# Weight scales from sums of squares on ScalarE in place of block maxima on VectorE, with two raw weight buffers

## The chip, the cores and the metric

The kernel runs on all 8 cores of one Trainium2 chip, each core with one of the eight batch entries and nothing sent between cores. The time is the device time of the slowest core, in microseconds. Of TensorE's clock the profile gives the granted share of full speed. Engines are named as in the profile: PE is TensorE (PEld its weight loads), DVE is VectorE, ACT is ScalarE, POOL is GpSimd, SP is SyncE, which issues most transfers.

## The reference

Four residual blocks on x (256 tokens of 256 features per core), with a context of 1601 tokens of 256 features. The change touches the first alone:

```python
ln_out = _ln(layernorm(x))                       # q, k, v, qx: fp8 round trip of ln_out / in_scale, times in_scale, times W
q, qx  = _ln(linear(ln_out, wq)), _ln(linear(ln_out, wqx))     # 8 groups, 2 heads each, 128 wide
k, v   = _ln(linear(ln_out, wk)), linear(ln_out, wv)           # one per group
kx, vx = _ln(context @ w_kx), context @ w_vx
core, xout = softmax(q k / sqrt(128)) v, softmax(qx kx / sqrt(128)) vx
x = x + (fp8(concat(core, xout) / smooth) @ wproj) * scales
```

The other blocks are a linear layer with the mean of eight factors, a linear attention with 16 heads over the context, and a feed-forward layer with ternary weights and the 102 largest of 1024 hidden values.

## The kernel before

Weights and operands of the first block's products are each split into two float16 parts (high and low), after a scaling that puts their largest magnitude near 2^14; three or two float16 products then stand for one float32 product. A **package** is what one group of heads needs: package p < 8 has 2048 columns of main weights (`wg[p]`: q, qx, k, v, then the two context parts, for both halves of the 256 features) and packages 2 to 9 have 1024 columns of output weights (`wp[p - 2]`). There are 10 packages. `load_package` (L367) loads one into the single float32 buffer `wraw`, after a wait that the package before has been split (`w_made`).

For each package VectorE works out one scale for each of three parts (weights with input scales, context weights, output weights). `block_maxima` (L1168) reduces magnitudes over blocks of 128 columns, multiplies the first twelve by the input scales and reduces again; `across` (L1143) takes the maximum over the 128 partitions by a transpose of 32 x 32 blocks, four small reductions, one more, a copy and four transposes back, all small instructions on VectorE with a `drain` between dependent ones. `package_scales` (L1188) makes from this the reciprocal scales (`rec`, `comb`) and the scales that undo them (`gsp`, `gv`, `cat_scale`, `proj_scale`). `split_weights` (L1205) writes the high parts (`ts`, L1122) and the low parts (L1217) into one of two float16 buffers `w16m`, `w16p`, in three pieces. Package 0 takes its maximum over partitions by a product with ones on TensorE, from line 1373 on.

The program has a prologue over 13 context tiles t of 128 tokens (features and key-value sums of the linear attention), in which package 1 is scaled at t = 4 and 5 and split at t = 6 to 8, and package 2 is reduced at t = 11. Then a loop over U = 0 to 40, written out by hand for every engine: G, r = divmod(U, 5) are the group and its unit. Unit r = 0 is the self-attention of the group (four score blocks, "the self unit"), r = 1 to 4 are two heads by two token tiles of cross attention over 1601 keys. In each unit TensorE makes the scores (`scores`, L839), VectorE the row maxima (`maxima`, L1234; L1239 for r = 0, L1241 else), ScalarE the exponentials (L602, L605) into `xp`, TensorE transposes them (`turn`, L864; L879), VectorE and ScalarE copy the result out (L1271, L561), and TensorE multiplies by the values. The items (`ITEMS`, L67) are pieces of the next group's projections, put between these by hand: TensorE makes one in a PSUM bank, ScalarE copies it out and frees the bank (`item`, L563). GpSimd normalises q and k rows (`normalise`, L414), makes low parts (L432) and rounds outputs (L439, L441).

VectorE's order in the loop: the unit's maxima, its share of the transposed copies, then at r = 0 `package_scales(G + 2)` and the first third of `split_weights(G + 2)`, at r = 4 `block_maxima(G + 3)` and `across`, then `probabilities` (normalising, which at r = 0 TensorE's transposes wait for), the other thirds of the split at r = 1 and 2, statistics of rows, quantising of outputs, and at r = 4 `accumulate` (L1293). `stay_busy` (L923) puts dummy products on TensorE where it would wait.

Of the kernel before, what the change touches and what calls it, by code (L numbers as in the profile page):

```python
# [45 lines left out]
TINY = 1e-30  # L46
LH, LD, LF = 16, 16, 64
# [57 lines left out]
def build(nc, x, ctx_t, mask, wg, wp, cols, rows, ident_in, gamma, beta, factors, w_small, wf, wsyn, wout, bv_rows, out):  # L105
    es = ExitStack()
    with es:
# [37 lines left out]
        fac_sb = sb("fac_sb", [P, KC, H])  # L145
# [3 lines left out]
        wblk = sb("wblk", [P, (WMAIN + WPROJ) // D])  # L149
        wmax, wscale = sb("wmax", [P, 4, 8]), sb("wscale", [P, 4, 8])  # L150
        wturn, wquad = sb("wturn", [P, 32]), sb("wquad", [32, 4])
        wall, wrow = sb("wall", [32, 1]), sb("wrow", [32, 32])
# [21 lines left out]
        wraw = sb("wraw", [P, WMAIN + WPROJ])  # L174
# [21 lines left out]
        fraw = sb("fraw", [P, 2, S])  # L196
# [3 lines left out]
        fsum = sb("fsum", [P, S])  # L200
# [18 lines left out]
        small_sb = wraw[:, 0:2 * KC * H].rearrange("p (m k h) -> p m k h", m=2, k=KC)  # L219
        gammav = wraw[:, 2 * KC * H:2 * KC * H + H]  # L220
        betav = wraw[:, 2 * KC * H + H:2 * KC * H + 2 * H]
        ffn_bias_rows, bo_rows = [wraw[:, 2 * KC * H + n * H:2 * KC * H + (n + 1) * H] for n in (2, 3)]
# [31 lines left out]
        bd_in, mask_in, syn_in, fac_in, raw_in, out_sent = sem("bd_in"), sem("mask_in"), sem("syn_in"), sem("fac_in"), sem("raw_in"), sem("out_sent")  # L254
# [17 lines left out]

        nat_in, var_ready, norm_ready = sem("nat_in"), sem("var_ready"), sem("norm_ready")
# [71 lines left out]

        def weight_parts(j, p):

            parts = []
            if p < NG:
                raw_, w_ = [a.rearrange("p (k n) -> p k n", k=KC) for a in (wraw[:, 0:WMAIN], w16m[j][:, 0, :])]  # L350
# [8 lines left out]
            if p >= 2:  # L359
                parts.append((wraw[:, WMAIN:], rec[:, j, 2:3], w16p[j][:, 0, :], w16p[j][:, 1, :]))  # L360
# [5 lines left out]
        def _(sp_):  # L366
            def load_package(p):  # L367

                if p:
                    sp_.wait_ge(w_made, p)  # L370
                if p < NG:
                    sp_.dma_start(wraw[:, 0:WMAIN], wg[p]).then_inc(raw_in, 16)
                if p >= 2:
                    sp_.dma_start(wraw[:, WMAIN:], wp[p - 2]).then_inc(raw_in, 16)
# [18 lines left out]
            sp_.dma_start(wraw[:, 2 * KC * H + 2 * H:2 * KC * H + 4 * H], rows[:, 0:2 * H]).then_inc(late_in, 16)  # L393
# [11 lines left out]
        def _(pool):  # L405
# [28 lines left out]
            def round_outputs():  # L434
# [4 lines left out]
                pool.tensor_tensor(fsum[:], fbf[:, k % 2, :], fm[:, k % 2, :], ALU.add)  # L439
# [117 lines left out]
        def _(act):  # L557
# [5 lines left out]
            def item(n, G, slot=0):  # L563
# [30 lines left out]
                if n in LAST_OF_BATCH:  # L594
                    act.drain().then_inc(nat_in, 1)
# [1060 lines left out]
```

## Time and profile before

| | us |
|---|---|
| median of 3 runs | 665.77 (664.67 to 666.27) |
| the profiled execution | 665.74 |
| its span, slowest core (core 1) | 663.9 |
| spans of the 8 cores | 653.7 to 663.9 |
| TensorE busy on core 1 | 564.0 (85%) |
| VectorE busy | 493.7 (74%) |
| ScalarE busy | 358.3 (54%) |
| GpSimd busy | 293.6 (44%) |

The busy times are sums over stages that have different limits: the prologue runs to about 110 us, the loop to about 525 us, the tail to the end. The span runs from the first to the last instruction of a core; 1.8 us lie outside it.

### The profile page before, as it was taken

To read this page: it belongs to the slowest core of one execution; us is meant where nothing else is said; L and a number is where in the kernel's file an instruction comes from. 1 tells how busy PE (TensorE), PEld (TensorE's weight loads), DVE (VectorE), ACT (ScalarE), POOL (GpSimd) and SP (SyncE) were. 2 spreads that over 40 slices of the span, in tenths; PEclk is the share of its full clock that TensorE was granted. 3 is DMA by queue.
4 is the path that set the end of the run, shared out by engine and by line. 5 is a ranking of instruction groups with operands and counts; after the bars stand their busy time and mean duration, and the time that the engine had idled before them with its cause. 6 is when DMAs were issued, how large, how long until landed. Compare 5 with 4: busy or idle time off the path is not lost.

```text
span 663.9 us, 10584 instructions; the slowest of 8 cores (653.7 to 663.9 us)
## 1 busy us (share of the span) xinstructions
PE 564.0 (85%) x3384; PEld 416.6 (63%) x3384; DVE 493.7 (74%) x1329; ACT 358.3 (54%) x683; POOL 293.6 (44%) x365
## 2 busy tenths in 40 slices
PE   1989997988898898898899999999989797877435
PEld 0457776566676676686677877787777675522122
DVE  4778836799889889879986887774686826479566
ACT  2563443558548546646835754774686464345520
POOL 2000434177257347445626624754471817234450
PEclk9999997999999999999988888888899998799959
DMA  7001020030020002003003001000453000000000
GB/s 227 1 20 46 1 96 0 1 96 1 1 76 21 1 7 90 1 2 95 2 1 96 1 1 33 0 2 5 126 134 127 0 1 1 0 0 1 1 0 16
DMA packets 5750, 22.14 MB, mean 33 GB/s; under 512 B 1216, under 2 KB 2368, under 8 KB 4288
## 3 DMA queue, kind: packets, MB, share of 16 engines
q1 hardware_dynamic: 5168, 20.88, 10.6%
q10 hardware_dynamic: 528, 0.59, 0.3%
q8 instruction: 27, 0.44, 0.3%
q14 instruction: 27, 0.22, 0.1%
HBM read 21.21 MB, written 0.26 MB: 32 GB/s over the span
## 4 chain that ended last, share of the span: by engine, by line
PE 35%; DVE 21%; issue 17%; POOLq 9%; DVEq 8%; POOL 3%; ACT 3%; ACTq 2%; DMA 1%; SPq 0%
PE pS L785 9%; PE pM L785 8%; PE pO L785 6%; PE pT L879 3%; DVEq L1242 3%; PE pT L980 3%; PE pS L995 2%; DVE wblk L1172 2%; DVE w16m L1217 2%; DVE diag L1122 1%; DVE bnst_k L1228 1%; ACTq L608 1%; ACT xp L605 1%; DVE fm L1122 1%; POOLq L533 1%
## 5 line engine op out<-in xcount | busy, mean ns | idle before, releaser
L785 PE MATMUL pO<-pT_cross,v 128*128 128x256 f32 (+3 forms) x442 | 102.9, 389 | 0.0
L785 PEld LDWEIGHTS pO<-pT_cross,v 128*128 128x128 f32 (+1 forms) x442 | 83.3, 204 | 10.4
L561 ACT ACTIVATE nat<-pM,gsp 128x256 f32<-128x256 f32 x82 | 36.4, 464 | 97.2 <-PE pM L785 95.4
L879 PE MATMUL pT<-ident,xp 128*128 128x128 f32 (+1 forms) x480 | 69.7, 287 | 11.5 <-DVE xp L1122 7.5
L785 PE MATMUL pS<-kx,qk 128*128 128x512 f16 (+1 forms) x384 | 75.7, 350 | 3.4 <-POOL kx L432 2.2
L605 ACT ACTIVATE xp<-pS,nmx,expscale 128x1601 f32<-128x1601 f32 x32 | 54.1, 1690 | 28.3 <-DVE nmx L1122 28.3
L879 PEld LDWEIGHTS pT<-ident,xp 128*128 128x128 f32 (+1 forms) x480 | 58.0, 147 | 15.5 <-DVE xp L1122 9.0
L1241 DVE TENSOR_REDUCE mx<-pS 128x1 f32<-128x1601 f32 x32 | 58.1, 1817 | 11.3 <-PE pS L785 11.0
L785 PEld LDWEIGHTS pS<-kx,qk 128*128 128x128 f16 x384 | 36.5, 102 | 43.6 <-issue 17.2
L785 PE MATMUL pM<-w16m,ctx_space 128*128 128x256 f16 (+1 forms) x456 | 60.4, 284 | 0.5
L929 PE MATMUL pS<-bd_sb,ident 128*128 128x512 f32 x88 | 45.1, 639 | 13.7 <-DVEq L1571 11.3
L420 POOL TENSOR_TENSOR vare_n<-mv_q,eps_col 128x10 f32<-128x10 f32 x8 | 1.7, 209 | 118.5 <-DVE mv_q L1231 118.5
L785 PEld LDWEIGHTS pM<-w16m,ctx_space 128*128 128x128 f16 (+1 forms) x456 | 45.1, 103 | 7.5 <-issue 1.1
L439 POOL TENSOR_TENSOR fsum<-fbf,fm 128x256 f32<-128x256 bf16 x32 | 21.4, 668 | 63.7 <-DVE fm L1123 62.4
L561 ACT ACTIVATE pT_cross<-pT 128x512 f32<-128x512 f32 (+1 forms) x96 | 43.4, 487 | 9.0 <-PE pT L879 3.8
L425 POOL TENSOR_TENSOR nat<-nat,rstd_n 128x1280 f32<-128x1280 f32 (+2 forms) x24 | 44.2, 1843 | 3.8 <-issue 0.5
L929 PEld LDWEIGHTS pS<-bd_sb,ident 128*128 128x128 f32 x88 | 16.0, 199 | 39.0 <-DVEq L1571 22.1
L432 POOL TENSOR_TENSOR kx<-stage,kx 128x512 f16<-128x512 f32 (+1 forms) x32 | 33.1, 1043 | 16.1 <-ACTq L593 15.0
L422 POOL TENSOR_TENSOR rstd_n<-vare_n,half_col 128x10 f32<-128x10 f32 (+2 forms) x24 | 38.4, 1601 | 3.7 <-issue 0.4
L432 POOL TENSOR_TENSOR qk<-stage,qk 128x512 f16<-128x512 f32 (+1 forms) x24 | 23.9, 996 | 36.1 <-ACTq L593 36.1
L763 ACT ACTIVATE pT_cross<-xp,bound 128x1024 bf16<-128x1024 f32 x23 | 26.5, 1151 | 24.8 <-POOLq L474 19.7
L589 ACT ACTIVATE stage<-pS,ln 128x512 f32<-128x512 f32 x30 | 23.4, 780 | 13.1 <-PE pS L834 10.5
(269 smaller groups left out, 1236.2 us busy)
## 6 DMA issues: line engine op xcount, KB each, us to landing
wraw<-wg SPq DMA_DIRECT2D x8, 1024.0 KB, 6.1
wraw<-wp SPq DMA_DIRECT2D x8, 512.0 KB, 7.3
nat<-factors SPq DMA_DIRECT2D x1, 2048.0 KB, 8.9
nat<-ctx_t SPq DMA_DIRECT2D x2, 800.5 KB, 9.9
w16m<-wsyn SPq DMA_DIRECT2D x1, 1024.0 KB, 5.4
w16m<-wout SPq DMA_DIRECT2D x1, 1024.0 KB, 8.9
stage<-w_small ACTq DMA_DIRECT2D x1, 512.0 KB, 5.4
wraw<-w_small SPq DMA_DIRECT2D x2, 256.0 KB, 10.6
```

Source lines behind the costliest of these rows:

```text
L422: pool.tensor_tensor(rstd_n[:, 0:n], vare_n[:, 0:n], half_col[:, 0:n], ALU.pow)
L425: pool.tensor_tensor(rows_, rows_, rstd_n[:, 0:n].unsqueeze(2).to_broadcast([P, n, D]), ALU.mult).then_inc(norm_ready, 1)
L432: pool.tensor_tensor(o[1], stage[:, k % 2, 0:w], o[0], ALU.subtract).then_inc(lo_made, 1)
L439: pool.tensor_tensor(fsum[:], fbf[:, k % 2, :], fm[:, k % 2, :], ALU.add)
L561: return act.activation(o, i, ACT.Copy, scale=scale)
L589: act.activation(stage[:, k % 2, 0:w], bank[:, 0:w], ACT.Identity, bias=ln16[:, 4 + c:5 + c], scale=ln16[:, c:c + 1]).then_inc(free, 1)
L605: i = act.activation(xp[:, b, 0:T], pS_all[:, 0:T], ACT.Exp, bias=nmx[:, b, 0:1], scale=expscale[:, 1:2], accum_out=rsum[:, b, 0:1])
L763: act.activation(compared[0], zw[:, 0, :], ACT.Sign, bias=bound[:], scale=-1.0, accum_out=count[:, 0:1])
L785: i = pe.matmul(o, a, b, start=first and n == 0, stop=last and n == len(pairs) - 1, skip_group_check=lax)
L879: i = pe.transpose(pT[c % 2][0:m, (t - lo) * P:(t - lo) * P + P], xp[:, b, at:at + m], ident[:])
L929: pe.matmul(pS[:, 3, :] if bank is None else bank, ident[:], bd_sb[:, 1, :], start=True, stop=True)
L1241: dve.tensor_reduce(mx[:, b, 0:1], pS_all[:, 0:T], AX.X, ALU.max)
```

## The change

It does four things. (1) For packages 1 to 9 the scale comes no longer from the largest magnitude but from the root of the sum of squares, which is at least as large: ScalarE squares and sums along each partition (`weight_squares`), TensorE sums over partitions with a product with ones (`sum_squares`, into bank 2 of `pS`), VectorE takes the root by halving the exponent bits (`weight_root`). Package 0 keeps its maxima. (2) There are two `wraw` buffers; a load waits for the split before last, and package 1's load for nothing. (3) To make room, `fraw` becomes `xn`, `fsum` the first half of `xT_space`, `fac_sb` lies in raw buffer 1, and ScalarE's squared values go as bfloat16 to `b_syn_rows`, a buffer that is loaded only after the last group. (4) Its description also says "self unit normalised first and then the split"; the lines of the loop that order `split_weights` and `probabilities` are the last lines below.

```diff
+HALF_BIAS = 127 << 22
...
-        wraw = sb("wraw", [P, WMAIN + WPROJ])
+        wraw = [sb(f"wraw{j}", [P, WMAIN + WPROJ]) for j in range(2)]
...
-        fraw = sb("fraw", [P, 2, S])
+        fraw = xn
...
-        fsum = sb("fsum", [P, S])
+        fsum = xT_space[:, 0:S]
...
+        fac_sb = wraw[1][:, 0:KC * H].rearrange("p (k h) -> p k h", k=KC)
+        wdump = b_syn_rows[:].bitcast(BF16)
...
             def load_package(p):
-                if p:
-                    sp_.wait_ge(w_made, p)
+                if p >= 2:
+                    sp_.wait_ge(w_made, p - 1)
...
+            def weight_squares(p, cols):
+                act.wait_ge(raw_in[p % 2], 16 * raw_loads(p))
+                if 0 in cols and p > 1:
+                    act.wait_ge(squares_full, p - 1)
+                main = wraw[p % 2][:, 0:WMAIN].rearrange("p (k n) -> p k n", k=KC)
+                for c in cols:
+                    if c < 2 and p < NG:
+                        part = [main[:, :, 0:6 * D], main[:, :, 6 * D:8 * D]][c]
+                        lo, hi = [(0, 6 * KC * D), (WPROJ, KC * 6 * D)][c]
+                        act.activation(wdump[:, lo:hi].rearrange("p (k n) -> p k n", k=KC), part, ACT.Square,
+                                       scale=max_in[:, 0:1] if c == 0 else 1.0, accum_out=wsquares[:, c:c + 1])
+                    if c == 2 and p >= 2:
+                        act.activation(wdump[:, 0:WPROJ], wraw[p % 2][:, WMAIN:], ACT.Square, accum_out=wsquares[:, 2:3])
+                i = act.drain()
+                if 2 in cols:
+                    i.then_inc(squares_ready, 1)
...
+                if t in (3, 4):
+                    weight_squares(1, [[0], [1, 2]][t - 3])
+                if t in (8, 9):
+                    weight_squares(2, [[0], [1, 2]][t - 8])
...
+                if r in (1, 2) and G + 3 < PACKAGES:
+                    weight_squares(G + 3, [[0], [1, 2]][r - 1])
...
+            def sum_squares(p, sums):
+                pe.wait_ge(squares_ready, p)
+                pe.matmul(sums, ones[:], wsquares[:], start=True, stop=True).then_inc(squares_full, 1)
...
+                        if c == 2 and u == 1:
+                            pe.wait_ge(wtop_ready, G + 2)
...
+                if u == 0:
+                    sum_squares(G + 2, pS[:, 2, 0:3])
...
+                if t == 5:
+                    sum_squares(1, pS[:, 2, 0:3])
...
+            def weight_root(p, sums):
+                dve.wait_ge(squares_full, p)
+                ts(wtop[:], sums, TINY, ALU.max).then_inc(wtop_ready, 1)
+                dve.drain()
+                ts(wroot[:].bitcast(U32), wtop[:].bitcast(U32), 1, ALU.logical_shift_right)
+                dve.drain()
+                ts(wroot[:].bitcast(U32), wroot[:].bitcast(U32), HALF_BIAS, ALU.add)
+                dve.drain()
...
-                if t == 4:
-                    block_maxima(1, 4)
-                    across()
                 if t == 5:
-                    package_scales(1, 4)
+                    weight_root(1, pS[:, 2, 0:3])
+                    package_scales(1)
                     statistics(0)
...
-                if t == 11:
-                    block_maxima(2, 5)
-                    across()
...
                 if U < STEPS:
                     maxima(U)
+                if r == 0 and G < NG:
+                    weight_root(G + 2, pS[:, 2, 0:3])
                 if turns:
                     take_turned(U - 1, 0)
                 quantise(U, 0)
                 if r == 0 and G < NG:
-                    package_scales(G + 2, G + 5)
-                if r == 4 and G + 3 < PACKAGES:
-                    block_maxima(G + 3, G + 6)
-                    across()
+                    package_scales(G + 2)
                 if r == 0 and G < NG:
                     split_weights(G + 2, 0)
                 if U == 2:
```

## Rows read from the trace of the kernel before

**Rows 1.** Cores: span, mean granted clock.
```profile
core 1: 663.9 us, clock 0.924
core 2: 656.0 us, clock 0.970
```

**Rows 2.** Stages, core 1: us; PE, PEld, DVE, ACT, POOL busy (x); clock, DMA, GB/s.
```profile
44.00:98.00 54.00, 52.10 (x366) 39.70 (x363) 37.55 (x128) 21.55 (x44) 14.37 (x10) 1.00 0.16 50
208.60:262.50 53.90, 47.38 (x339) 37.63 (x338) 47.58 (x139) 33.27 (x68) 28.45 (x28) 1.00 0.10 30
330.00:485.00 155.00, 152.54 (x930) 119.65 (x928) 113.29 (x353) 88.52 (x180) 77.94 (x72) 0.81 0.12 33
```

**Rows 3.** The same, core 4.
```profile
240.00:390.00 150.00, 148.34 (x899) 118.26 (x898) 118.32 (x356) 91.07 (x184) 82.35 (x77) 0.81 0.09 33
```

**Rows 4.** Timeline, VectorE, core 1, one seam: start us, us, instruction.
```profile
208.56 3.34 DVE L1172 TENSOR_REDUCE wblk<-wraw 128x24 f32<-128x3072 f32 x1
...
214.83 0.85 DVE L1156 STREAM_TRANSPOSE wscale<-wrow 32x32 f32<-32x32 f32 x4
...
217.47 1.21 DVE L1239 TENSOR_REDUCE mx<-pS 128x4 f32<-128x1024 f32 x1
```

**Rows 5.** Timeline, TensorE, the same seam; in brackets idle time, releaser.
```profile
213.15 1.47 PE L785 MATMUL pS<-qk 128*128 128x256 f16 x12
...
227.65 1.09 PE L879 MATMUL pT<-ident,xp 128*128 128x128 f32 x8 [1.92 <-DVE xp L1122]
```

**Rows 6.** Timeline, VectorE, core 3: first maximum of three groups.
```profile
326.17 1.21 DVE L1239 TENSOR_REDUCE mx<-pS 128x4 f32<-128x1024 f32 x1
...
379.84 1.21 DVE L1239 TENSOR_REDUCE mx<-pS 128x4 f32<-128x1024 f32 x1
...
430.86 1.23 DVE L1239 TENSOR_REDUCE mx<-pS 128x4 f32<-128x1024 f32 x1 [0.78 <-PE pS L785]
```

**Rows 7.** The same, core 1.
```profile
325.09 1.21 DVE L1239 TENSOR_REDUCE mx<-pS 128x4 f32<-128x1024 f32 x1
...
380.44 1.22 DVE L1239 TENSOR_REDUCE mx<-pS 128x4 f32<-128x1024 f32 x1
...
435.61 1.23 DVE L1239 TENSOR_REDUCE mx<-pS 128x4 f32<-128x1024 f32 x1 [1.22 <-PE pS L785]
```

**Rows 8.** Timeline, core 1, end of the prologue: TensorE, VectorE, TensorE.
```profile
101.41 0.82 PE L785 MATMUL pO<-pT_cross,ctx_space 128*65 128x256 f16 x6
...
105.61 0.48 DVE L1410 SCALAR_TENSOR_TENSOR pT_cross<-pO,lscale,bvv 65x256 f32<-65x256 f32 x1
...
106.69 2.78 PE L995 MATMUL pS<-pT_cross 65*128 65x34 f32 x16 [1.89 <-DVE pT_cross L1122]
```

**Rows 9.** Groups of instructions, core 1: count | busy us, mean ns | idle before.
```profile
L605 ACT ACTIVATE xp<-pS,nmx,expscale 128x1601 f32<-128x1601 f32 x32 | 54.1, 1690 | 28.3 <-DVE nmx L1122 28.3
...
L561 ACT ACT_TABLE_LOAD x1 | 1.3, 1283 | 9.0 <-issue 9.0
...
L661 ACT ACTIVATE pT_cross<-stage 128x512 f32<-128x512 f32 x2 | 1.2, 614 | 0.0
...
L661 ACT ACTIVATION_READ_ACCUMULATOR pT_cross<-stage 128x1 f32 x2 | 0.4, 188 | 0.0
...
L952 PE MATMUL pM<-lsquares,ones 128*128 128x2 f32 x2 | 0.6, 349 | 11.9 <-ACTq L662 11.9
...
L1122 DVE TENSOR_SCALAR wtop<-wscale 128x3 f32<-128x3 f32 x10 | 2.4, 238 | 0.1
...
L1177 DVE TENSOR_TENSOR wblk<-wblk,colv x8: 173/840/948, 29.6 to 375.4; 128x12 f32<-128x12 f32 x8
```

**Rows 10.** Timeline, ScalarE, core 1, after unit r = 1.
```profile
237.61 0.48 ACT L561 ACTIVATE nat<-pM,gsp 128x256 f32<-128x256 f32 x1 [2.59 <-PE pM L785]
```

**Rows 11.** DMA issues with us to landing; timeline of TensorE's start.
```profile
bd_sb<-wf ACTq DMA_DIRECT2D x8, 8.0 KB, 8.4
...
17.84 7.59 PE L929 MATMUL pS<-bd_sb,ident 128*128 128x512 f32 x12
```

More of the change, by code:

```diff
@@ L144, in build @@
         mask_sb = sb("mask_sb", [P, TT])
-        fac_sb = sb("fac_sb", [P, KC, H])
         kvbd = sb("kvbd", [P, LH // 2, 2 * VW])
-        wblk = sb("wblk", [P, (WMAIN + WPROJ) // D])
+        wblk = sb("wblk", [P, WMAIN // D])
         wmax, wscale = sb("wmax", [P, 4, 8]), sb("wscale", [P, 4, 8])
-        wturn, wquad = sb("wturn", [P, 32]), sb("wquad", [32, 4])
-        wall, wrow = sb("wall", [32, 1]), sb("wrow", [32, 32])
+        max_in, wsquares, wroot = sb("max_in", [P, 1]), sb("wsquares", [P, 3]), sb("wroot", [P, 3])
         wtop = sb("wtop", [P, 3])
@@ L253, in build @@
         ctx_in = [sem(f"ctx_in{k}") for k in range(KC)]
-        bd_in, mask_in, syn_in, fac_in, raw_in, out_sent = sem("bd_in"), sem("mask_in"), sem("syn_in"), sem("fac_in"), sem("raw_in"), sem("out_sent")
+        bd_in, mask_in, syn_in, fac_in, out_sent = sem("bd_in"), sem("mask_in"), sem("syn_in"), sem("fac_in"), sem("out_sent")
+        raw_in = [sem(f"raw{j}_in") for j in range(2)]
         NEARLY, NLATE = 3, 7
@@ L344, in finished_at, with raw_loads @@
             return [(g, h) for g, h, part, after in outputs_at(U) if part not in (HALF[0], TILE[0]) and after == late]
+        def raw_loads(p):
+            return sum((q < NG) + (q >= 2) for q in range(p % 2, p + 1, 2))
         def weight_parts(j, p):
@@ L349, in weight_parts @@
             if p < NG:
-                raw_, w_ = [a.rearrange("p (k n) -> p k n", k=KC) for a in (wraw[:, 0:WMAIN], w16m[j][:, 0, :])]
+                raw_, w_ = [a.rearrange("p (k n) -> p k n", k=KC) for a in (wraw[j][:, 0:WMAIN], w16m[j][:, 0, :])]
                 wl_ = w16m[j][:, 1, :].rearrange("p (k n) -> p k n", k=KC)
@@ L492, in _ @@
             pool.memset(kvbd[:], 0.0)
+            pool.memset(wsquares[:], 0.0)
             pool.memset(wmax[:], 0.0)
@@ L1141, in apply_x @@
                 dve.drain()
-            def across():
+            def weight_root(p, sums):
+                dve.wait_ge(squares_full, p)
+                ts(wtop[:], sums, TINY, ALU.max).then_inc(wtop_ready, 1)
                 dve.drain()
-                dve.transpose(wturn[:], wmax[:].rearrange("p k c -> p (k c)"))
+                ts(wroot[:].bitcast(U32), wtop[:].bitcast(U32), 1, ALU.logical_shift_right)
                 dve.drain()
-                for q in range(4):
-                    dve.tensor_reduce(wquad[:, q:q + 1], wturn[32 * q:32 * q + 32, :], AX.X, ALU.max)
+                ts(wroot[:].bitcast(U32), wroot[:].bitcast(U32), HALF_BIAS, ALU.add)
@@ L1168, in block_maxima @@
[L1168 to L1172 removed]
+            def block_maxima():
+                dve.wait_ge(raw_in[0], 16)
+                dve.tensor_reduce(wblk[:], wraw[0][:, 0:WMAIN].rearrange("p (b n) -> p b n", n=D), AX.X, ALU.max,
@@ L1181, in block_maxima @@
-                if p >= 2:
-                    dve.tensor_reduce(wmax[:, k % 4, 2:3], wblk[:, WMAIN // D:], AX.X, ALU.max)
-            def raw_loads(p):
-                return sum((q < NG) + (q >= 2) for q in range(p + 1))
-            def package_scales(p, k):
-                j = p % 2
-                scales(k, 3, TOP, winv[:], rec[:, j, :])
+                byk = wblk[:].rearrange("p (k b) -> p k b", k=KC)
+                dve.tensor_tensor(byk[:, :, 0:6], byk[:, :, 0:6], col["in_blocks"].rearrange("p (k b) -> p k b", k=KC), ALU.mult)
```

57 lines of the change are left out of this document (22 added, 35 removed).

## The prediction

> **What bounds the kernel now.** I read the cores first [rows 1]: the time is that of the slowest core, and the eight fall into two kinds. Core 1, the slowest, has a mean granted clock of 0.924 and ends 7.9 us after core 2, at 0.970; cores 0, 4 and 5 are like core 1, the other three like core 2. Then the table by stage of core 1 [rows 2]. From 44 to 98 us TensorE is busy 52.1 of 54 us: the prologue is its own. In a loop group at clock 1.00 (208.6 to 262.5) TensorE is busy 47.4 of 53.9 and VectorE 47.6; with the gaps of some 80 ns between VectorE's dependent instructions VectorE has almost no room left. From 330 to 485 us the clock is 0.81 and TensorE is busy 152.5 of 155: there it is the bound, whatever VectorE does. Core 4 shows the same stretch at another place, 240 to 390 [rows 3].
>
> Last the timeline of VectorE at the seam of two groups [rows 4]. In unit r = 4 (U % 5) the weight maxima run from 208.56 to the end of the four transposes at 215.68: 3.34 us of reduction over 3072 columns, then some 3.8 us of small steps, 7.1 in all. TensorE's scores of the next unit are issued from 213.15 [rows 5] and over by 214.6, but their maximum starts at 217.47.
>
> **What the two states are worth.** The trace holds the experiment already. Core 3 keeps clock 1.00 through the loop. With the long reduction its first maximum of a group comes 53.67 us after the last (326.17 to 379.84); packages 8 and 9 have only 1024 columns to reduce and no three small steps, by the code, so some 3 us less, and the next distance is 51.02 (379.84 to 430.86), with VectorE idle 0.78 us, waiting for TensorE [rows 6]. So the first 2.65 us count and the rest of the 7.1 us turns into waiting. On core 1 at 0.81 the same two distances are 55.35 and 55.17 [rows 7]: worth 0.2 us.
>
> **The change, part by part.** The sum is made against the profiled execution, 665.74 us (span 663.9 and 1.8 around it); the median shown is 665.77, so the two are the same.
>
> (a) *Package 2's maxima leave the prologue* (t = 11). TensorE's product for the last value tile is over at 102.23; VectorE, behind the block, takes it up at 105.61, and TensorE idles 1.89 us before its key-value product [rows 8]. VectorE's last statistics follow, and on them GpSimd's third normalisation. Without the block all these start 3.4 us earlier. Bounds: 0 and -7.3 (the whole stretch); I take -3.2, this distance less the 0.2 of a semaphore's way. Package 1's block at t = 4 stands where TensorE hardly idles: 0.
>
> (b) *ScalarE's squares.* 1536 columns cost just under the 1.69 us of a 1601-column exponential, 512 cost 0.61, and 1024 on the line between them 1.1, each with an accumulator read of 0.19 [rows 9]: 1.9 us after unit r = 1, 2.1 after r = 2. In the loop ScalarE sits idle 2.59 us at the end of r = 1, waiting for TensorE [rows 10], and as long at the end of r = 2; both squares fit: 0, with some 0.5 us to spare. In the prologue package 2's first square stands ahead of tile 9's two Relus and of the copy of item 12; TensorE's next item waits about 0.5 us for that bank. The bf16 dump goes to a buffer that is loaded only after the last group. The kernel has a single table load, of 1.3 us, and Square, Copy and Exp all run after it [rows 9], so Square brings none.
>
> (c) *The sum over partitions on TensorE*: a [128 x 128] by [128 x 3] f32 product like the one of rows 9 (two instructions, from start to end about 0.56 us cold, 0.45 warm). Nothing waits for it but VectorE's weight_root, and that stands behind a 1.2 us maximum. Where TensorE is the bound it counts in full: 0.45 in the prologue (t = 5; with (b) +0.95), 0.55 at 0.81 in each of the groups G = 5 and 6, +1.1. At clock 1.00 VectorE sets the seam and it is hidden in TensorE's 1.92 us of waiting for the normalised self unit [rows 5]. The wait that the second scores get at bank 2 is for weight_root's first instruction, right behind the maximum that the scores' own s_free wait already stands on: 0.
>
> (d) *weight_root on VectorE*: two further three-column operations (0.24 us each with their gap; the clamp only moves) [rows 9]. They stand between the maximum and the split, which TensorE waits for: +0.4 for r = 0 of G = 0 to 4 at 1.00 and of G = 7: +2.4. Bounds 0.2 and 0.8, if PSUM or the semaphore takes longer.
>
> (e) *Block maxima and across leave r = 4.* Four seams at clock 1.00 (G = 0 to 3): 4 x -2.65 = -10.6. Bounds: -1 each, if another stall between VectorE and GpSimd takes the place (the 12-element product of the maxima takes 0.17 us at best and 0.84 in the middle [rows 9]), and -6.5 each, all that TensorE idles in a group. G = 4 at 0.81: -0.2. G = 5 to 6 remove the short block: VectorE waited behind it already, 0.
>
> (f) *Two raw buffers.* Load 1 no longer waits for the split of package 0, later loads wait for the split before last. The reduction, the first reader, never sat idle for its load before (its start in rows 4 follows VectorE's own work without a gap), so this opens time that nobody was short of: 0. Package 1 now joins the opening burst, 1 MB behind the bias and mask on SP's queue; the small wf transfers on the other queue land in 8.4 us and TensorE's first dummies, at 17.84, need them [rows 11]. I take 0, bounds 0 and +3. Reusing xn, xT_space and raw buffer 1 for fraw, fsum and fac_sb adds no wait: their earlier readers are past, and their later writers come after the loop.
>
> (g) *The self unit normalised first*: the few words name it, but in the diff the split of r = 0 still stands ahead of probabilities. I count 0. If the order did change, most of TensorE's 1.92 us per group would be on offer.
>
> Sum: -3.2 + 0.95 + 1.1 + 2.4 - 10.6 - 0.2 = -9.55, so 656.2 us.
>
> **The rivals.** *More time at 0.81 (17%).* After the change TensorE is busy 47.8 of some 51.4 us at clock 1.00, 93% in place of 88%. A group at 0.81 then costs 55.9 (55.35 + 0.55) against 51.45: 4.45 us for each further group that falls in the low stretch. One or two more: 660.7 to 665.1. For it: the low stretch exists on two pairs of cores. Against: both low stretches are about as long (150 us and more), at places 90 us apart, and half the cores never had one. *Low clock through the loop (7%), the slower end.* It decides from about three further groups on (656.2 + 3 x 4.45 = 669.6); with all four 674.0, and what VectorE saves is worth nothing. The Trainium skill (TensorE: Matmul & The Clock Gate, the note on the peak-current limiter in Part 1) has dense matmuls on three cores of a die bring the whole die to 13/16 of the clock for as long as the load lasts; by that rule 674 would be the outcome. The trace agrees only in the level, 0.81: it holds two cores of a die, and not throughout.
>
> *ScalarE overhangs (10%).* If the squares end 0.4 us past each gap, the item copies and so TensorE's banks come late: 0.8 us in each of eight groups, 662.6. *No low clock on the slowest core (7%).* From core 2's 656.0: -3.2 + 0.95, five seams -13.25, weight_root 8 x 0.4: 643.7, and 1.8 around it, 645.5. *VectorE's room also unties later units (7%)*, about 1 us per group more: 648.
>
> **How the numbers follow.** The forecast has 52%, with a range of its own of 652 to 660. 646 to 665 leaves out the slower case and most of the case without low clock. About 0.3% (2 us) can be told from no change, so faster is below 663.8: the forecast, the two faster rivals, and two thirds of the first and third rival, 0.85; slower, 0.06; the rest 0.09.
>
> **What would show it.** Right: no wblk reduction after 30 us; at a seam at clock 1.00 VectorE idle 3 to 4 us in r = 4, the maximum of r = 0 waiting for TensorE; seams some 51.4 us apart at 1.00 and 55 to 56 at 0.81; Square rows inside ScalarE's gaps; TensorE still waiting about a microsecond for xp in r = 0. Wrong: more than 200 us at 0.81 on the slowest core; TensorE waiting for ScalarE's copies in r = 2 and 3; the first dummies of TensorE starting after 18 us.

## The result and the profile after

Ratio of the changed kernel to the one before: **0.987, 95% interval 0.9845 to 0.9896**, so 1.3% faster, about 657.4 us against 666.0. (The median of all four executions of the changed kernel, 661.4, holds two in which a pair of cores had a granted clock of 0.90 and took some 10 us longer; the ratio leaves them out.) The profiled execution took 656.99 us. The forecast was 656.2, with a range of 646 to 665.

The cores, with their mean granted clock; they now differ little, where [rows 1] had 656 and 664:

```profile
core 3: 650.8 us, clock 0.944
core 7: 655.2 us, clock 0.941
```

The stages of core 7, the slowest (columns as in [rows 2]):

```profile
46.00:98.00 52.00, 49.96 (x352) 38.15 (x350) 33.45 (x115) 25.38 (x51) 14.40 (x10) 1.00 0.16 62
214.46:266.72 52.26, 47.38 (x340) 37.84 (x339) 42.26 (x123) 36.09 (x74) 28.44 (x27) 1.00 0.08 31
330.00:485.00 155.00, 139.75 (x995) 112.02 (x996) 117.63 (x337) 102.13 (x207) 87.94 (x82) 0.99 0.11 33
525.00:600.00 75.00, 66.44 (x215) 36.63 (x214) 46.53 (x67) 34.00 (x49) 29.93 (x66) 0.77 0.00 1
```

Against [rows 2]: VectorE's work in a group fell from 47.6 to 42.3 us, TensorE's stayed at 47.4, and the group is 1.6 us shorter. The stretch from 330 to 485 us has its clock back (0.81 before). The last row is a surprise: the low clock now stands behind the loop, from about 525 us on, on all eight cores.

One seam on VectorE and then on TensorE (timeline, core 7), which answers to [rows 4, 5]:

```profile
258.00 1.82 DVE L1267 TENSOR_REDUCE mx<-pS 128x1 f32<-128x1601 f32 x1
...
261.99 0.16 DVE L1276 RECIPROCAL rinv<-rsum 128x1 f32<-128x1 f32 x1 [1.28 <-ACTq L634]
...
264.98 0.88 DVE L1323 SCALAR_TENSOR_TENSOR xres<-pM,proj_scale,xres 128x256 f32<-128x256 f32 x2 [2.07 <-PE pM L817]
266.72 1.23 DVE L1265 TENSOR_REDUCE mx<-pS 128x4 f32<-128x1024 f32 x1 [0.87 <-PE pS L817]
268.03 0.74 DVE L1165 TENSOR_SCALAR nmx<-mx,expscale 128x4 f32<-128x4 f32 x1
...
268.92 0.47 DVE L1165 TENSOR_SCALAR wroot<-wtop 128x3 uint32<-128x3 uint32 x1
269.46 0.17 DVE L1165 TENSOR_SCALAR wroot<-wroot 128x3 uint32<-128x3 uint32 x1
...
272.16 1.68 DVE L1165 TENSOR_SCALAR w16m<-wraw,comb 128x256 f16<-128x256 f32 x3
...
279.26 1.82 DVE L1267 TENSOR_REDUCE mx<-pS 128x1 f32<-128x1601 f32 x1
```

```profile
266.52 0.28 PE L874 MATMUL pS<-wsquares,ones 128*128 128x3 f32 x2
...
278.14 1.09 PE L920 MATMUL pT<-ident,xp 128*128 128x128 f32 x8 [1.45 <-DVE xp L1165]
```

In r=4 (258.00 to 266.72) VectorE now idles three times, 4.2 us together, and waits for TensorE at the end. In r=0 (266.72 to 279.26) it has no wait at all: 12.5 us of work, and TensorE waits 1.45 for its xp, as it did before (1.92 in [rows 5]).

ScalarE's squares (timeline of ScalarE, core 7, r=1 and r=2):

```profile
285.39 1.57 ACT L615 ACTIVATE b_syn_rows<-wraw,max_in 128x1536 bf16<-128x1536 f32 x1
286.86 0.20 ACT L615 ACTIVATION_READ_ACCUMULATOR b_syn_rows<-wraw,max_in 128x1 f32 x1
288.10 0.47 ACT L569 ACTIVATE nat<-pM,gsp 128x256 f32<-128x256 f32 x1 [1.04 <-PE pM L817]
...
297.70 0.63 ACT L615 ACTIVATE b_syn_rows<-wraw 128x512 bf16<-128x512 f32 x1
...
298.31 1.05 ACT L618 ACTIVATE b_syn_rows<-wraw 128x1024 bf16<-128x1024 f32 x1
...
300.40 0.47 ACT L569 ACTIVATE nat<-pM,gsp 128x256 f32<-128x256 f32 x1 [0.95 <-PE pM L817]
```

They sit in the gaps foreseen [rows 10], with 1.04 and 0.95 us of them left; each square is followed by a read of its sum, 0.20 us.

**Three lengths used below.** I cut every core's span in three: from the first dummy products of TensorE to the maximum of U = 0 (the *prologue*), from there to the maximum of r=0 of the last group (the *loop*: seven distances like those of [rows 6]), and from there to the last instruction of VectorE (the *tail*). At a clock of 1.00:

| | prologue | loop, mean of cores | its seven distances |
|---|---|---|---|
| before (cores 2, 3, 6, 7) | 94.6 | 367.4 | 50.9, 53.9, 53.8, 53.8, 53.7, 51.0, 50.4 |
| after (all 8) | 91.6 | 362.7 | 50.2, 52.2, 52.2, 52.2, 52.4, 53.2, 50.2 |

So the change itself is worth 3.0 + 4.7 = 7.7 us where the clock does not interfere. What the profiles' slowest cores add to that: core 1 before needed 378.0 for its loop, 10.5 more than cores at 1.00, and 171.3 for its tail; core 7 after needs 363.2 and 178.3. Loop -14.8, tail +7.0, prologue -3.0, first dummies +2.05 later (17.84 and 19.89): -8.75, which is the difference of the two executions.

### The profile page after: what moved, and what is told of

Its sections match the earlier page's. It is cut to its first block, busy times and chain, and to the rows that moved or that the text cites. A ratio compares the mean times of both kernels' runs of the same rounds, so it can differ in the third digit from the quotient of the medians.

```text
span 655.2 us, 10521 instructions; the slowest of 8 cores (650.8 to 655.2 us)
## 1 busy us (share of the span) xinstructions
PE 554.8 (85%) x3402; PEld 405.4 (62%) x3402; DVE 460.6 (70%) x1211; ACT 379.9 (58%) x727; POOL 293.3 (45%) x366
## 4 chain that ended last, share of the span: by engine, by line
PE 28%; issue 19%; DVE 19%; POOLq 10%; DVEq 8%; ACT 8%; POOL 4%; ACTq 4%; DMA 2%
PE pS L817 7%; PE pM L817 7%; PE pO L817 4%; DVEq L1268 4%; ACT xp L631 3%; PE pT L1021 3%; PE pS L1036 3%; PE pT L920 2%; DVE w16m L1243 2%; ACTq L634 2%; DVE w16m L1165 2%; DVEq L1241 2%; DVE bnst_k L1254 2%; DMA bd_sb<-wf 2%; POOLq L447 1%
## 5 line engine op out<-in xcount | busy, mean ns | idle before, releaser
L817 PE MATMUL pO<-pT_cross,v 128*128 128x256 f32 (+3 forms) x442 | 95.7, 369 | 0.0
L817 PEld LDWEIGHTS pO<-pT_cross,v 128*128 128x128 f32 (+1 forms) x442 | 78.2, 192 | 8.6
L920 PE MATMUL pT<-ident,xp 128*128 128x128 f32 (+1 forms) x480 | 66.5, 278 | 13.5 <-DVE xp L1165 8.2
L817 PE MATMUL pS<-kx,qk 128*128 128x512 f16 (+1 forms) x384 | 72.1, 338 | 6.0 <-POOL kx L439 4.8
L920 PEld LDWEIGHTS pT<-ident,xp 128*128 128x128 f32 (+1 forms) x480 | 55.1, 143 | 17.8 <-DVE xp L1165 9.8
L970 PE MATMUL pS<-bd_sb,ident 128*128 128x512 f32 x88 | 54.4, 757 | 7.8 <-DVEq L1592 5.7
L817 PE MATMUL pM<-w16m,ctx_space 128*128 128x256 f16 (+1 forms) x456 | 56.7, 273 | 0.6 <-ACT stage L597 0.3
L446 POOL TENSOR_TENSOR xT_space<-fbf,fm 128x256 f32<-128x256 bf16 x32 | 21.4, 668 | 61.0 <-DVE fm L1166 59.7
L970 PEld LDWEIGHTS pS<-bd_sb,ident 128*128 128x128 f32 x88 | 18.9, 233 | 38.8 <-DVEq L1592 18.4
L1276 DVE RECIPROCAL rinv<-rsum 128x1 f32<-128x1 f32 (+1 forms) x40 | 6.5, 162 | 34.2 <-ACTq L634 34.2
```

The costliest lines, as they stand in the source:

```text
L446: pool.tensor_tensor(fsum, fbf[:, k % 2, :], fm[:, k % 2, :], ALU.add)
L817: i = pe.matmul(o, a, b, start=first and n == 0, stop=last and n == len(pairs) - 1, skip_group_check=lax)
L920: i = pe.transpose(pT[c % 2][0:m, (t - lo) * P:(t - lo) * P + P], xp[:, b, at:at + m], ident[:])
L970: pe.matmul(pS[:, 3, :] if bank is None else bank, ident[:], bd_sb[:, 1, :], start=True, stop=True)
```

## The experiments

Twelve runs: three of unaltered kernels, eight edits and one edit once more. All but e10 have a ratio to runs of the kernel before on their own chip. The changed kernel was repeated on the chip of e0 to e2, e4 and e8 to e10, but not on that of e3, e5, e6 and e7 (kernel before 661.2 us) nor on that of e11 (664.7). There the comparison with it rests mostly on the distances, which repeat within 0.1 us from the third group on. Prologue, loop, distances (means over the eight cores) and rows are of each run's own profile; in the loop all of them had a clock of 1.00, short drops apart.

### The changed kernel again, and the kernel before again

No edit. e0_after_again and e9_after_third are the changed kernel, e10_before_again the kernel before.

> The changed kernel once more, unaltered, as the measure for the others of this chip. In its first profile no core had a granted clock of 0.81 in the loop over the units, and all eight cores had it from about 523 us to the end, where the stretch from the maximum of r=0 of the last package to the end took 176.3 to 178.5 us against 170.3 to 172.5 before. Theory A, the low clock is something that the chip hands out per execution, to a pair of cores or to all, whatever the kernel: this profile shows 0.81 elsewhere than the first did, and where the tail stands at 1.00 it takes about 171 us. Theory B, the changed kernel brings the low clock into the tail itself: the tail again stands at 0.81 on all cores and takes 176 to 178. Either way, where the clock is 1.00 the distances between the maxima of r=0 of successive packages are again 52.2 (5 us more or less nowhere), and the ratio to the kernel before is between 0.984 and 0.990.

> The changed kernel unaltered, a third time, beside the variant with the later packages' scales in r=4, so that the two can be compared on one chip: ratio to before between 0.986 and 0.991, distances 49.8 to 51.3, 51.6 to 52.4, 52.2, 52.2, 52.4, 53.2, 50.2. Of the clock: in one profile of it all cores had 0.81 in the tail, in the next six of eight, with 176 to 178 us for the tail against 170 to 172.5 on the cores at 1.00. Theory A, the low clock is handed out per execution and core whatever the kernel: some cores of this profile have the tail at 1.00 and take 170 to 172.5. Theory B, it belongs to the changed kernel: at least six cores at 0.81 again.

> The kernel before, unaltered, with a profile of its own: where does the clock of 0.81 stand? In the profile that the prediction read, it stood on cores 0 and 1 from about 329 to 487 us and on cores 4 and 5 from 235 to 393 us, and on no core in the tail. Theory A, its place is a matter of the execution and not of the kernel: here it stands elsewhere or on other cores, or in the tail. Theory B, it belongs to the work of the kernel before: pairs of cores again in the loop, for about 157 us each. Where the clock is 1.00 the distances are again 53.8 (51.0 for the first, 51.0 and 50.4 for the last two).

Ratios 0.9883 (0.9844 to 0.9922) and 0.9871 (0.9843 to 0.9899). Loops 362.8 and 363.1. In the first of the two profiles six of eight cores have 0.81 in the tail (all but 4 and 5), in the second four (2, 3, 6 and 7). Stages of the first, core 0 and then core 4:

```profile
530.00:600.00 70.00, 61.55 (x179) 32.41 (x178) 45.90 (x63) 30.56 (x45) 29.19 (x67) 0.77 0.00 1
```

```profile
530.00:600.00 70.00, 54.80 (x175) 28.93 (x174) 52.31 (x71) 33.43 (x50) 32.19 (x80) 0.95 0.00 1
```

Core 0's tail takes 177.7 us and core 4's 170.2: the low clock costs some 7 there. And the kernel before, on core 0 of its new profile:

```profile
330.00:485.00 155.00, 139.78 (x1003) 111.53 (x1002) 127.26 (x379) 96.47 (x194) 84.36 (x78) 1.00 0.13 43
545.00:600.00 55.00, 48.00 (x138) 25.63 (x137) 35.70 (x43) 23.22 (x35) 25.07 (x52) 0.75 0.00 1
```

This execution of the kernel before, 666.33 us, has no low clock in the loop on any core (367.5 in the mean, as at 1.00 in the first profile) and 0.81 in the tail on all eight (176 to 181 us). So **the place of the low clock differs between executions of one kernel**: theory A in all three. It costs 5 to 10.5 us where it falls, and the two executions of the kernel before, with it in the loop (665.74) and in the tail (666.33), come out alike. No profile of the changed kernel has it in the loop; that it cannot stand there is not shown.

### The removals alone

From the kernel before (e1_remove_only); package_scales of packages 1 to 9 uses package 0's maxima with a raised floor, and piece 0 of a split waits for its load:

```diff
-                if t == 4:
-                    block_maxima(1, 4)
-                    across()
...
-                if t == 11:
-                    block_maxima(2, 5)
-                    across()
...
-                if r == 4 and G + 3 < PACKAGES:
-                    block_maxima(G + 3, G + 6)
-                    across()
```

> The kernel before with the block maxima and the transposes across of packages 1 to 9 left out and nothing in their place (their scales come from package 0, so the weights are scaled otherwise than in the reference); one raw buffer as before. It is the change with its removals alone. Theory A, my reading of the changed kernel's trace: the removal is worth 2.8 us at each r=4 and the whole of it stays, so the distance between maxima of r=0 falls from 53.8 to 51.0 at a clock of 1.00, against the 52.2 of the changed kernel, the 1.2 to 1.35 between them being the root and its shifted waits in r=0. Prologue 3 us earlier than before, loop 11 us shorter, time about -2.1% against before where the clock is alike (0.979). Rival B, that the maximum of r=4 was only partly on the path and another wait of r=0 gives part of it back whatever stands there: the distance stays at 52.0 or more and the ratio at 0.986. Rival C, one raw buffer now comes late (its load is issued only after the split of the package before): the splits wait for it, and the distance grows above 53.

Ratio 0.9821 (0.9777 to 0.9864). Prologue 90.9 (-3.7), loop 358.4 (-9.1), distances 48.5, 52.0, 51.9, 51.9, 51.8, 51.9, 50.4. Theory A asked for 51.0 and is wrong; **rival B is right**: 2.8 us are saved in r=4 and 0.95 given back in r=0. Rival C falls: with one raw buffer no distance but that of the group before last grew. Where the 0.95 goes, the rows of VectorE and GpSimd tell. First the kernel before, core 3 (timeline; VectorE, then GpSimd):

```profile
275.30 0.74 DVE L1122 TENSOR_SCALAR comb<-colv,rec 128x12 f32<-128x12 f32 x1
...
277.41 0.74 DVE L1122 TENSOR_SCALAR w16m<-wraw,comb 128x256 f16<-128x256 f32 x3
```

```profile
274.86 1.54 POOL L432 TENSOR_TENSOR kx<-stage,kx 128x512 f16<-128x512 f32 x2 [0.16 <-issue]
```

Then the removals alone, core 4:

```profile
262.67 1.23 DVE L1241 TENSOR_REDUCE mx<-pS 128x4 f32<-128x1024 f32 x1 [0.87 <-PE pS L785]
263.97 0.73 DVE L1122 TENSOR_SCALAR nmx<-mx,expscale 128x4 f32<-128x4 f32 x1
...
267.31 1.90 DVE L1122 TENSOR_SCALAR w16m<-wraw,comb 128x256 f16<-128x256 f32 x3
```

```profile
267.94 1.58 POOL L432 TENSOR_TENSOR kx<-stage,kx 128x512 f16<-128x512 f32 x2 [0.16 <-issue]
```

Before, GpSimd's additions to kx ended at 276.40, a microsecond ahead of the split's first three products, which took 0.74. With VectorE earlier they coincide, and the same three take 1.90 (1.68 in the changed kernel, beside GpSimd's 271.97 to 273.55). The 12-element product comb, which used to be caught (0.74), takes 0.23 now, and nmx, which used to take 0.23, takes 0.73. In short, 1.16 and 0.50 longer against 0.51 shorter; smaller differences bring the sum to the 0.95. Such a stall is hardly idle time in the profile: it makes the instruction itself longer. The Trainium skill (SBUF — State Buffer, Who interferes with whom) has VectorE in its two-port modes and GpSimd take one pair of ports for a whole instruction, whoever issues first, while the other stands; the rows agree, down to a four-element nmx of the changed kernel (core 7) that takes 0.74 and ends at 268.77, where GpSimd's addition of 267.57 ends (1.16 long).

### Parts of what was added

e3_no_squares: the squares are left out, the column of sums is a constant.

```diff
-            pool.memset(wsquares[:], 0.0)
+            pool.memset(wsquares[:], 1e7)
...
-                    if c < 2 and p < NG:
+                    if c < 0 and p < NG:
...
-                    if c == 2 and p >= 2:
+                    if c < 0 and p >= 2:
```

> The changed kernel without ScalarE's squares and their reads (the column of squares is a constant, so packages 1 to 9 are scaled otherwise than in the reference); TensorE's sum, VectorE's root and the two buffers stay. Theory A: the squares (3.4 us of ScalarE's work in each group, in front of which it used to wait 2.60 us for TensorE, of which 1.04 and 0.95 are left) lie in idle time, so the distance between maxima of r=0 stays at 52.2 at a clock of 1.00 and the time at the changed kernel's within 0.3%; the prologue comes at most 0.5 us earlier. Rival B: the squares push ScalarE's later copies and exponentials, and are what gives back the missing gain: distance 51.3 or less and a time 1% below the changed kernel's.

Loop 363.0, distances as in the changed kernel; prologue 91.2 (-0.4). Theory A: the squares are free in the loop. (Ratio 0.9905, 0.9881 to 0.9928, on a chip where the kernel before took 661.2; the interval overlaps the changed kernel's, and nothing is gained.)

e6_no_root: shift and addition left out.

```diff
-                ts(wtop[:], sums, TINY, ALU.max).then_inc(wtop_ready, 1)
-                dve.drain()
-                ts(wroot[:].bitcast(U32), wtop[:].bitcast(U32), 1, ALU.logical_shift_right)
-                dve.drain()
-                ts(wroot[:].bitcast(U32), wroot[:].bitcast(U32), HALF_BIAS, ALU.add)
+                ts(wroot[:], sums, TINY, ALU.max).then_inc(wtop_ready, 1)
                 dve.drain()
```

> The changed kernel without the shift and the addition of the root (the sum of squares itself goes into the scale of packages 1 to 9, so these are scaled otherwise than in the reference). The maximum against TINY, which reads the sum, stays. Against the kernel with the removals alone, whose distance was 51.9 at a clock of 1.00, the changed kernel's 52.2 is 0.3 longer. Theory A, the two operations and their drains are this 0.3: distance 51.7 to 51.9 and the time about 0.3% below the changed kernel's at most. Rival B, the 0.3 is TensorE's wait for the sum and the stall of VectorE in nmx beside GpSimd, and the two operations are hidden: distance stays at 52.2.

Loop 360.2 (-2.7), distances 49.5, 52.5, 52.1, 52.0, 52.0, 52.1, 50.0, ratio 0.9867 (0.984 to 0.9895), where e3, with the loop of the changed kernel, has 0.9905 on the same chip. Theory A for the middle groups (51.9 to 52.2 by core, against 52.2); and the distance before last falls by 1.1, from 53.2. The two operations are 0.2 to 0.4 in a middle group, and leaving them out is worth 2.7 in all. Of the 1.1 of that one group, 0.3 lies in r=0 and 0.7 in r=3, where no instruction of the root stands. There the distance between the two maxima is 8.73 without the root and 9.45 with it, on all eight cores. First without it (core 4, both engines in order of time):

```profile
411.12 0.23 DVE L1166 TENSOR_SCALAR fm<-fm 128x256 bf16<-128x256 bf16 x1
...
411.32 0.67 POOL L439 TENSOR_TENSOR qk<-stage,qk 128x256 f16<-128x256 f32 x1 [0.66 <-ACTq L601]
```

Then the changed kernel, core 4:

```profile
413.88 0.67 POOL L439 TENSOR_TENSOR qk<-stage,qk 128x256 f16<-128x256 f32 x1 [0.66 <-ACTq L601]
...
414.04 0.60 DVE L1166 TENSOR_SCALAR fm<-fm 128x256 bf16<-128x256 bf16 x1 [0.43 <-issue]
```

Without the root VectorE's product goes first and takes 0.23. In the changed kernel it comes late (0.43 idle) and takes 0.60, beside GpSimd's addition. So 0.7 of the 2.7 is not the root's own work but one more meeting of the two engines. Up to there the rows of this unit agree within 0.02 us in both kernels; what turns the order is not known.

e2_late_load: package 1's load waits for the split of package 0.

```diff
-                if p >= 2:
-                    sp_.wait_ge(w_made, p - 1)
+                if p:
+                    sp_.wait_ge(w_made, max(p - 1, 1))
```

> The changed kernel with the load of package 1 held back until the split of package 0 is made, as it was before the change; the second buffer stays. It undoes the opening burst of transfers alone. Theory A, from the starts of the first dummy matrix products (17.8 to 21.1 us after, 17.8 before on core 1): the burst delays the opening by 0.5 to 1 us on average, so the start comes back by as much and the time by 0.1% or less. Rival B, the burst is the unexplained part of the gain lost: first dummies 2 us or more earlier on the slowest cores and the time 0.3% shorter. Rival C, the second buffer lets package 1 be ready early and this loses it: the split of package 1 at the key products waits, start unchanged, end of the prologue 1 us later.

Ratio 0.988 (0.9831 to 0.9929), loop 363.0, prologue 91.5: rivals B and C fall. First dummies at 19.1 us in the mean of cores. The ten profiles with the early load have 19.0 to 20.2, in the mean 19.8, the other four (two of the kernel before, e1 and this one) 19.1 to 19.8, in the mean 19.4. If the burst costs anything it is 0.4 us, and less than the scatter.

### The order of r=0, and the scales in r=4

e5_self_first does what the change's few words say and its diff does not:

```diff
-                if r == 0 and G < NG:
-                    split_weights(G + 2, 0)
...
                 if U < STEPS:
                     probabilities(U)
+                if r == 0 and G < NG:
+                    split_weights(G + 2, 0)
```

> The changed kernel with the split of package G+2 moved behind the probabilities of r=0 (the reciprocals of the sums and the four scaled tiles xp), which today come after it. In the changed kernel TensorE waits 1.45 us for xp in r=0, while the split's first three products take 1.68 us together beside GpSimd's additions to kx (271.97 to 273.55 on core 7) against 0.74 in the kernel before, where GpSimd had ended 0.9 us earlier. Theory A: VectorE's fast copies into f16 stand while GpSimd works, so behind xp, at about 274.4, they take 0.74 again, this pays for VectorE's wait of 0.9 for the exponentials, and TensorE has xp 3 us earlier: its wait of 1.45 goes, and the distance falls from 52.2 to 51.2 or less. Rival B, the path runs over VectorE, whose maximum of r=1 comes last whatever the order: TensorE's wait only moves to the scores or the copies of r=1, distance 52.0 or more. Rival C, the 1.68 is not GpSimd's doing but comes with the place behind the scales: it stays at 1.6 behind xp, and the distance grows by 0.8.

Ratio 0.9949 (0.9922 to 0.9976), loop 365.7: slower than the changed kernel (362.7 to 363.1) by the loop. Distances 54.2, 52.3, 52.2, 52.2, 52.3, 53.2, 49.3. VectorE and then GpSimd of core 0:

```profile
272.16 1.22 DVE L1265 TENSOR_REDUCE mx<-pS 128x4 f32<-128x1024 f32 x1 [0.87 <-PE pS L817]
...
278.46 0.18 DVE L1276 RECIPROCAL rinv<-rsum 128x4 f32<-128x4 f32 x1 [0.94 <-ACTq L634]
...
279.80 0.73 DVE L1165 TENSOR_SCALAR w16m<-wraw,comb 128x256 f16<-128x256 f32 x3
...
284.65 1.82 DVE L1267 TENSOR_REDUCE mx<-pS 128x1 f32<-128x1601 f32 x1
```

```profile
277.40 1.54 POOL L439 TENSOR_TENSOR kx<-stage,kx 128x512 f16<-128x512 f32 x2 [0.16 <-issue]
```

The split, now behind GpSimd's end at 278.94, takes 0.73 again: rival C falls, and the stall is GpSimd's doing. But the 0.95 saved is the 0.94 that VectorE waits for the exponentials, and the maximum of r=1 comes 12.5 us after that of r=0 as before. TensorE's wait for xp is gone and worth nothing: **rival B, VectorE sets r=0**. In group 0 the exponentials are late: VectorE waits 1.3 to 3.3 us for them by core, with the split behind that wait, and the first distance is 4.0 longer (54.2 against 50.2).

e4_scales_in_r4: sum_squares, weight_root and package_scales of package G + 3 in r=4 (package 2 at U = 0).

```diff
-                if r == 0 and G < NG:
-                    weight_root(G + 2, pS[:, 2, 0:3])
+                if U == 0:
+                    weight_root(2, pS[:, 2, 0:3])
...
-                if r == 0 and G < NG:
-                    package_scales(G + 2)
+                if U == 0:
+                    package_scales(2)
...
                 if r == 4 and 1 <= G < NG - 1:
                     accumulate(G - 1)
+                if r == 4 and G + 3 < PACKAGES:
+                    weight_root(G + 3, pS[:, 2, 0:3])
+                    package_scales(G + 3)
```

> The changed kernel with the sum of squares, the root and the package scales of package G+3 moved from r=0 of the next package into r=4, where VectorE stands idle for 1.28, 2.07 and 0.87 us. The split stays at r=0. Theory A: VectorE has room there for the root (1.0 us) and the scales (about 2 us), so r=0 loses 3 us of VectorE's work of which about half was on the path (TensorE waits 1.45 us for xp there), and r=4 gains at most 0.5: distance 50.6 to 51.0 at a clock of 1.00 against 52.2, and a ratio to before of 0.976 to 0.981. Rival B, VectorE's idle time in r=4 lies behind waits that its next work has anyway, so what is put there moves the copy of p or the maximum of the next unit: distance 52 or more and the ratio that of the changed kernel, 0.987.

Ratio 0.9832 (0.9786 to 0.9879), loop 360.0, distances 50.9, 52.9, 51.9, 51.9, 52.0, 50.6, 49.9. The mechanism of r=0 is as theory A has it (3.2 us less there), but r=4 gets 2.9 longer, not 0.5: in the middle groups rival B, 0.3 gained. VectorE's row of r=4 and r=0 on core 0:

```profile
262.74 0.87 DVE L1326 SCALAR_TENSOR_TENSOR xres<-pM,proj_scale,xres 128x256 f32<-128x256 f32 x2 [2.25 <-PE pM L817]
263.53 0.15 DVE L1168 TENSOR_SCALAR wtop<-pS 128x3 f32<-128x3 f32 x1
...
265.73 1.24 DVE L1168 TENSOR_SCALAR cat_scale<-inv_smooth,gv 128x2 f32<-128x2 f32 x2
...
267.16 1.22 DVE L1268 TENSOR_REDUCE mx<-pS 128x4 f32<-128x1024 f32 x1
```

The scales stand behind accumulate, after VectorE's two idle stretches and not in them; 3.6 us follow where only 0.87 was free, two 2-column products stalled beside GpSimd (1.24) among them. The gain is in the last two groups: 50.6 and 49.9 against 53.2 and 50.2. In their r=4 stand packages 8 and 9, of which only one scale is made beside the reciprocal, and r=4 grows by 0.9 there instead of 2.9.

e7_r4_and_self_first puts both edits together.

> The kernel with the scales in r=4 (distances 51.8 in the middle, 50.6 and 49.9 behind it, ratio 0.983) with the split behind the probabilities of r=0 as well. There VectorE is free at about 269.3 and the exponentials of r=0 end at about 270.5, so it waits 1.2 for them; the split's first products, 1.64 beside GpSimd's additions, fall to 0.74, and TensorE's wait for xp (0.98) goes. Theory A: distance 50.8 to 51.2 in the middle and a ratio of 0.976 to 0.980. Rival B, VectorE sets the path of r=0 and the wait of 1.2 is only half paid: distance 51.9 to 52.3, ratio 0.983 to 0.986.

Ratio 0.996 (0.9937 to 0.9982), loop 367.5, distances 53.7, 54.9, 52.7, 52.7, 52.8, 51.4, 49.3: rival B and worse. The maximum of r=1 came 10.1 us after that of r=0, against 9.3 with the scales in r=4 alone: the wait for the exponentials, 1.80 us against 0.94 in e5, is not paid for.

e8_late_packages_in_r4 is e4 with `G <= 2` in place of `U == 0` and `2 <= G` added to the condition in r=4.

> The changed kernel with the sum, the root and the package scales in r=4 for packages 5 to 9 alone; packages 2 to 4 keep them in r=0. With all of them in r=4 the distances between maxima of r=0 were 51.3 and 52.5 for the first two groups (changed kernel: 49.8 and 52.4 on the same core of another profile), 51.8, 51.8, 52.0, 50.6 and 49.9 for the others (52.2, 52.2, 52.4, 53.2, 50.2). Theory A, the two parts are independent: this one has 49.8, 52.4 and then 51.8, 51.8, 52.0, 50.6, 49.9, so it is 4.1 us shorter than the changed kernel where the clock is 1.00, 0.6% of the time, and 0.9805 to 0.983 of the kernel before. Rival B, the start of a group depends on where the scales of the group before stood: the third group gains nothing and the sum is 3 us or less, 0.4% of the time.

Ratio 0.9842 (0.9821 to 0.9864), loop 362.3, only 0.4 to 0.8 below the changed kernel. The third group took 55.1: in it VectorE makes the scales of package 4 in r=0 and of package 5 in r=4, and pays for both. Theory A is wrong, rival B holds and was too kind. Where work is moved a stage ahead, the group in which the move begins does it for two packages. e4's first two groups take 1.4 us more than the changed kernel's (103.8 against 102.4), where its middle groups gain; that this is the same payment is argued, not shown.

e11_r4_again is e4 unaltered.

> The changed kernel with the sum, the root and the scales of all later packages in r=4, once more and in more rounds, since its first ratio, 0.983, overlapped the changed kernel's 0.988 of the same chip. The distances of its first profile summed to 359.9 us over seven groups against 363 of the changed kernel, 0.5% of the time, while moving only packages 5 to 9 gave 361.6, since its third group paid for both places (55.1). Theory A, the 3 to 3.5 us are real: ratio between 0.981 and 0.985, upper end of the interval below 0.987, sum of the distances again 359.9 to 360.2. Rival B, the first ratio was scatter: ratio 0.986 or more.

Ratio 0.9826 (0.9808 to 0.9843), loop 359.9: theory A. **This version beats both kernels**: 1.7% below the kernel before, where the changed kernel's repeats have 0.988 and 0.987 (the lower end of the second, 0.9843, is the upper end of this one), with 359.6 to 360.2 us in the loop by core against 362.3 to 363.8.

## Why the prediction came out as it did

The time was met within 1.2 us (657.4 by the ratio), the direction and the range too. The mechanism was right in kind: the block maxima leave VectorE's path and little comes back in their place. The sum behind it was not right in all its terms, and that it met the time is partly luck. The profiled execution is 8.75 us shorter, and 9.55 was said. By parts, slowest core against slowest core: prologue -3.0 (said -2.25), the loop without the low clock -4.3 (said -10.6 - 0.2 + 2.4 + 1.1 = -7.3), the low clock's move from loop to tail -10.5 + 7.0 = -3.5 (no term), the later start +2.05 (no term). The loop gained 3.0 us less than said, and the clock gave 3.5 that nothing in the sum held.

- **(a) to (c), prologue.** -3.2 + 0.95 = -2.25 was said, -3.0 measured. The removals alone gave -3.7; the squares cost 0.4 (e3), and 0.3 is left for the sum and the root. TensorE's sum takes 0.28 us, not 0.45; the kernel before has such a product of 0.28 us at 516.37 (core 1, L1042). What the sum costs at 0.81, the 2 x 0.55 of the forecast, no run shows: no core had that clock in the loop.
- **(b) squares in the loop:** 0 said, 0 measured (e3).
- **(d) weight_root:** 0.4 per r=0 said, 0.2 to 0.4 measured in the middle groups, 2.7 in all (e6) against 2.4 in the sum. The total is close partly by chance: 0.7 of it is a stall in r=3 of the group before last, which I did not have.
- **(e) is the step that failed in size.** "4 x -2.65" took what [rows 6] show between a group with the long reduction and one with the short. The reduction's 2.8 us do leave r=4 (11.5 to 8.7 between the two maxima), but in r=0, 11.25 became 12.2 with nothing added there. A middle seam is worth 1.9; with 2.4 for the first, four of 1.9 and 0.9 lost in the group before last the loop is 9.1 shorter (e1), where five times 2.65 would be 13.25. The bound that I gave, that a stall between VectorE and GpSimd takes the place, was what happened; its sign was in [rows 9], in the 12-element product at 0.84 us. The group before last, put at nothing, grew: 51.0 before, 51.9 with the removals, 53.2 after.
- **(f)** 0 said; loop and prologue unchanged by e2, the opening within 0.4.
- **(g)** 0 was right, as the order was not changed. "Most of TensorE's 1.92 us per group would be on offer" was wrong: with the order changed TensorE stops waiting and nothing is gained (e5).
- **The clock.** I charged the low stretch to the kernel's slowest core as a fixture: one seam fewer at 1.00, +1.1 for TensorE's sum at 0.81. It is not one (e10). At 1.00 all through, my terms make -2.25 - 13.25 + 3.2 = -12.3, against -7.7 measured.
- **Rivals.** "More time at 0.81", as a result of the denser TensorE, is not borne out: TensorE is as busy in a group as before (47.4) and the loop had 1.00. "Low clock through the loop" did not come. The rule of the Trainium skill cited with it (TensorE: Matmul & The Clock Gate, Part 1) would have all four cores of a die at 13/16 while dense products last: here eight cores ran the loop at 1.00 in all three profiles of the changed kernel and in the second of the kernel before, and by the measurement that outcome did not come. "ScalarE overhangs": no, the loop is as long without the squares (e3). "VectorE's room unties later units": no, the distances within a middle group are 9.2, 13.1 and 8.7 in both.
- **Of the marks to look for**, the maximum of r=0 waiting for TensorE, 4.2 us idle in r=4 (3 to 4 was said), squares in the gaps and the remaining wait for xp all appeared. Seams at 51.4 did not (52.2), and that was the sign of the wrong term. "First dummies after 18 us" was no good mark: cores scatter from 17.8 to 21.5 before and from 17.8 to 22.0 in the three profiles after.

What stays open: 1.8 us of the loop. The removals alone have 358.4 and the changed kernel without the root's two operations (e6) 360.2; 1.5 of it lies in the first two groups (100.5 against 102.0). Half of that, 0.7, is another stall, in r=3 of group 0: with the removals alone VectorE's product fm starts at 145.71 and takes 0.23, ahead of GpSimd's product on nat (146.03); in the changed kernel GpSimd's starts at 147.09 and fm, at 147.10, takes 1.96 (core 4 of each; 8.66 against 9.38 between the maxima, on all eight cores). It is there without the squares and without the root too. Why GpSimd goes first is not known; the wait for the sum and the second buffer were not tried each by itself.

## What to carry to other kernels

When work leaves an engine, the engine's next fast instructions slide against its neighbour's: ask what GpSimd does at the new time, since a stall between the two shows mostly as a longer instruction and not as idle time. Where one engine has no wait between two milestones, ask first whether it sets that stretch: here TensorE's wait inside VectorE's was worth nothing (e5). Before a low clock is charged to a kernel or its cores, take a second profile of the same kernel.

## What the hardware showed unexpectedly

A granted clock of 0.81 stood on four of eight cores for about 158 us each within the loop in one execution of the kernel before, and on all eight cores only from about 530 us on in another. In the executions profiled here it cost 5 to 10 us in the tail, and 10.5 in the loop of the slowest core. Two-column products on VectorE took 1.24 us beside GpSimd instead of 0.37, and three columns 1.13 instead of 0.22: such a stall lasts until GpSimd's instruction is over, whatever VectorE's own size.
